# Attention value products: one round of 512 columns for each group of four tiles, in place of two rounds of 256

## What was changed

Each group's value products are issued once over all 512 queries, behind the second score, in place of once over 256 queries behind the second score and once behind the fourth. The wait for the exponentials of the group, the order of accumulation and the count of the semaphore are otherwise the same.

```diff
-            def values_product(b, q, half):
+            def values_product(b, q):
 
                 g, t = q // T, q % T
                 u = UNITS * b + g
-                if half == 0:
-                    if t == 0:
-                        pe.wait_ge(s_vst, u + 1)
-                        pe.wait_ge(s_oev, u)
-                    pe.wait_ge(s_exp, TILES * UNITS * b + G * (q + 1))
-                own = bass.ts(half, S // 2)
+                if t == 0:
+                    pe.wait_ge(s_vst, u + 1)
+                    pe.wait_ge(s_oev, u)
+                pe.wait_ge(s_exp, TILES * UNITS * b + G * (q + 1))
                 for j in range(G):
-
-                    last = nc.tensor.matmul(pv_ps[32 * j:32 * j + 32, own], v_st[:, g, t, j, :],
-                                            probs[:, q % 4, j, own], start=(t == 0 and half == 0),
-                                            stop=(t == T - 1 and half == 1), skip_group_check=True)
-                if half:
-                    last.then_inc(s_pv, 1)
+                    last = nc.tensor.matmul(pv_ps[32 * j:32 * j + 32, :], v_st[:, g, t, j, :], probs[:, q % 4, j, :],
+                                            start=(t == 0), stop=(t == T - 1), skip_group_check=True)
+                last.then_inc(s_pv, 1)
@@ def quad
-                    if q:
-                        values_product(b, q - 1, half)
-                    elif not first:
-                        values_product(b - 1, QUADS - 1, half)
+                    if half == 0 and q:
+                        values_product(b, q - 1)
+                    elif half == 0 and not first:
+                        values_product(b - 1, QUADS - 1)
@@ behind the last quad
-            for half in range(2):
-                values_product(B - 1, QUADS - 1, half)
+            values_product(B - 1, QUADS - 1)
```

## The computation

```python
qh = _split_heads(layer_norm(q, ln_q_g, ln_q_b) @ w_q.T)
kh = _split_heads(layer_norm(k, ln_k_g, ln_k_b) @ w_k.T)
vh = _split_heads(layer_norm(v, ln_v_g, ln_v_b) @ w_v.T)
scores = jnp.einsum('bhqp,bhkp->bhqk', qh, kh) / jnp.sqrt(jnp.float32(P_S))
attn = jax.nn.softmax(scores, axis=-1)
ctx = jnp.einsum('bhqk,bhkp->bhqp', attn, vh)
ctx = ctx.transpose(0, 2, 1, 3).reshape(b, q_l, H_S)
out = ctx @ w_fc.T + b_fc
return q + out
```

## Baseline

| what | before |
|---|---|
| time, median of 3 runs | 289.34 us (288.68 to 289.8) |
| span of the profiled execution | 287.6 us |
| TensorE matmul busy | 275.5 us (96%) |
| VectorE busy | 212.8 us (74%) |
| ScalarE busy | 194.5 us (68%) |
| L720 (value products) in the chain of waits | 25% of the span |
| L720 instructions from 145 to 190 us | 232 |
| L720 instructions from 235 to 270 us | 200 |
| granted TensorE clock after 100 us | 1.00 |

### One profiled run, no edit

How to read it: one execution, slowest core, us unless ns; L and a number is a source line. 1 busy time by engine, 2 the same in 40 slices (tenths; PEclk the granted TensorE clock), 3 DMA queues, 4 the chain that set the end, 5 groups by cost and what they waited for, 6 DMA issues and landing times.

```text
span 287.6 us, 6153 instructions
## 1 busy us (share of the span) xinstructions
PE 275.5 (96%) x1828; PEld 107.8 (37%) x1828; DVE 212.8 (74%) x292; ACT 194.5 (68%) x364; POOL 73.5 (26%) x127
## 2 busy tenths in 40 slices
PE   8698997899899999999999999999999999999995
PEld 3355563734333233332333333233332333323384
DVE  4889794769978777787877878787787878735056
ACT  2286784682677777777777777777877777697700
POOL 9223654361721020202102020210206062020052
PEclk9999999799999999999999999999999999999999
DMA  7767998696645134140514415342341531112346
GB/s 217 249 232 280 289 314 302 203 309 228 220 114 148 67 103 121 52 140 32 160 42 126 132 41 153 93 159 55 112 125 48 145 115 39 38 39 80 113 149 215
DMA packets 31153, 41.71 MB, mean 145 GB/s; under 512 B 4256, under 2 KB 23968, under 8 KB 31136
## 3 DMA queue, kind: packets, MB, share of 16 engines
q1 hardware_dynamic: 31136, 41.50, 45.9%
HBM read 22.32 MB, written 18.97 MB: 144 GB/s over the span
## 4 chain that ended last, share of the span: by engine, by line
PE 76%; issue 7%; DVE 5%; DMA 4%; SPq 4%; POOL 1%; ACT 1%; POOLq 0%; ACTq 0%; DVEq 0%
PE ps L720 25%; PE ps L705 23%; PE ps L681 18%; PE ps L735 4%; DMA q_rows<-parts 3%; DVE neg_max L546 2%; PE ps L637 2%; DMA bias<-b_fc 2%; SPq L175 1%; PE ps L657 1%; SPq L171 1%; POOL parts L305 1%; PE ps L630 1%; DVE rest L538 1%; PE ps L690 1%
## 5 line engine op out<-in xcount | busy, mean ns | idle before, releaser
L546 DVE TENSOR_REDUCE neg_max<-ps 128x2 f32<-128x1024 f32 x128 | 155.8, 1224 | 41.0 <-PE ps L681 40.9
L468 ACT ACTIVATE probs<-ps 128x512 f32<-128x512 f32 x256 | 139.1, 595 | 40.3 <-PE ps L705 39.4
L681 PE MATMUL ps<-ks,qs 96*128 96x512 bf16 x256 | 95.4, 381 | 1.4 <-DVE neg_max L546 1.1
L705 PE MATMUL ps<-qs,ks 99*128 99x512 bf16 x256 | 96.4, 384 | 0.1
L720 PE MATMUL ps<-probs,v_st 128*32 128x256 f32 x1024 | 81.6, 391 | 0.0
L705 PEld LDWEIGHTS ps<-qs,ks 99*128 99x128 bf16 x256 | 23.9, 97 | 61.1 <-ACT probs L468 45.9
L322 POOL TENSOR_TENSOR m_parts<-neg_max,zeros 128x16 bf16<-128x16 f32 x16 | 3.6, 222 | 147.3 <-DVE neg_max L546 147.3
L720 PEld LDWEIGHTS ps<-probs,v_st 128*32 128x32 f32 x1024 | 20.2, 108 | 53.7 <-issue 52.3
L681 PEld LDWEIGHTS ps<-ks,qs 96*128 96x128 bf16 x256 | 24.7, 98 | 21.4 <-DVE neg_max L546 4.8
L305 POOL TENSOR_TENSOR parts<-rest,parts 128x512 bf16<-128x512 f32 x16 | 18.2, 1156 | 34.1 <-ACT parts L413 34.1
L400 ACT ACTIVATE lnT<-ps,lnc 128x512 f32<-128x512 f32 x24 | 16.9, 780 | 10.0 <-PE ps L630 10.0
(11 more groups left out here) (46 smaller groups left out, 151.3 us busy)
## 6 DMA issues: line engine op xcount, KB each, us to landing
qs<-q_rows SPq DMA_DIRECT2D x16, 384.0 KB, 4.1
ks<-k_rows SPq DMA_DIRECT2D x16, 384.0 KB, 4.7
unit_out<-o_sb SPq DMA_DIRECT2D x16, 256.0 KB, 2.0
q_rows<-parts SPq DMA_DIRECT2D x8, 384.0 KB, 3.6
k_rows<-parts SPq DMA_DIRECT2D x8, 384.0 KB, 3.1
cin<-context SPq DMA_DIRECT2D x4, 512.0 KB, 4.4
q_rows<-parts SPq DMA_DIRECT2D x8, 256.0 KB, 3.5
k_rows<-parts SPq DMA_DIRECT2D x8, 256.0 KB, 3.4
```

The source lines that it names most:

```text
L468: nc.scalar.activation(probs[:, q % 4, s % G, :], score_bank(m, last)[0], ACT.Exp, scale=SCALE)\
L546: nc.vector.tensor_reduce(neg_max[:, g, 2 * h:2 * h + 2, t], scores, AX.X, ALU.max, negate=True).then_inc(s_red, 1)
L681: r = nc.tensor.matmul(bank[:, j % 2, :], qs[0:ROWS, g, j, bass.ts(t, P)], ks[0:ROWS, g, j, :], start=True, stop=True)
L705: nc.tensor.matmul(bank, ks[0:ROWS + MROWS, g, j, bass.ts(t, P)], qs[0:ROWS + MROWS, g, j, :], start=True, stop=True).then_inc(s_st, 1)
```

## Expected

The prediction took TensorE to bound the stage before, and a loop through ScalarE after. Its terms, +4.5 us ordinary groups, +2 us last groups, -0.2 us end switch, stood behind 294.5 us, 8 times in 10 between 287 and 300.

## Measured

Run time went up by 0.9%.

The kernel after takes 291.92 us (median of 4 runs, 291.12 to 292.71) against 289.01 us (288.31 to 289.8) for the kernel before in the same comparison: a ratio of 1.009, 95% interval 1.0059 to 1.0122. The ratio is an estimate over the runs and not the quotient of the two medians, which is 1.010. The change makes the kernel 2.9 us slower: a small loss, but clear of noise. The forecast was 294.5 us.

The account below looks back on a forecast made before the run.

Parts of the forecast that it names:

- the loop: Ordinary groups: score, two exponentials, second score, value round with two score banks take 3.09 us, or 3.18 with a weight-load surcharge.
- 0.09 us of weight load at the score that waits for ScalarE: Score after a wait in ordinary groups: probably pays the switch's 0.09 us for loading weights, raising 3.09 to 3.18 us.
- The term of 4.5 us: Ordinary groups: removed TensorE time returns as waits, about +0.08 us on some 56 groups, +4.5 us.
- The last groups were put at +2 us: Last six groups, four score banks: a long value round delays the third score, 0.38 us a group, +2 us.
- the long round was reckoned at 0.43 us more: 512-column value round: two passes per column group, about 0.57 + 0.43 = 1.00 us.
- - 0.2: End of the attention: one switch less gives 0.2 us back.
- The rival of the prediction: Ordinary groups: ScalarE wait shorter, TensorE stays the bound, 0.23 us off 56 groups, 276 us; faster overall 0.19.
- TensorE's own work: Ordinary groups: falls from 3.10 to about 2.87 us a group with one switch less.

## Looking back

### Why the direction was right and the loss was put too high

**The main cause: the freed TensorE time turned into waits for ScalarE.** One round of 512 columns took 1.00 us against two of 0.57 us with a switch each, and TensorE's busy time in the value products fell by 13.4 us. But four score products now stand in one run, there are two score banks, and the second score of a group needs the last exponential of the group before. Score, two exponentials, second score, maximum product, value round make a loop: 0.42 us until the exponential starts, 1.09 for two exponentials, 0.05 back to TensorE, 0.23 + 0.31 to the value round, 1.00 for it, 3.10 us. TensorE's own work had been 2 x 1.55 = 3.10 us. With each of the first two maximum products of a group moved ahead of the score beside it, which takes one of them out of the loop, the kernel with the long round took 283.01 us in place of 291.92, and 0.9783 of before (0.974 to 0.9827). The same move on the kernel with two rounds gave 288.83 us, 0.9998 of before (0.9973 to 1.0023). So the gain was there, and the loop held it back.

**Why it ended slower and not equal.** The attention is 3.2 us longer in the trace of the kernel after. At each of three changes of batch the first score waits for one exponential more than it needs; between two short rounds that cost 0.02 us (1.57 us for the half, 123.64 to 125.21 us in the trace before, in place of 1.55), inside the run of four scores 0.44 us. With that wait relaxed by one, the attention went from 198.0 to 196.7 us, so 1.3 us of the loss. In the last groups, with four banks and no maximum products, the exponentials set the pace, and ScalarE runs dry behind a long round: 1.07 us from the round of the last batch's ninth group to the end, of which 0.64 came back with the value products of the seven groups behind the ninth in two rounds again. The ordinary groups lose about 0.7 us together: four of them take 12.58 us (146.46 to 159.04 in the trace after) in place of 12.53 (133.10 to 145.63 in the trace before), in 14 units. That adds up to 3.1 of the 3.2 us. In the times the two small parts can't be told from noise: the kernel after took 291.92 us, with the wait at the change of batch relaxed 291.22, and with the last groups in two rounds besides 290.80. Their sizes come from the traces.

**The step that failed: 0.09 us of weight load at the score that waits for ScalarE.** The prediction read 0.31 - 0.22 = 0.09 us at the switch to the value products as weights loaded with nothing to hide under, and charged the same again to the score that comes after a wait. That made the loop 3.18 us, and 4.5 us on 56 groups. The trace of the kernel after has 3.10 us. A score that had waited, at 161.60 us, is followed by its maximum product at 161.83, 0.23 us later, where unhindered ones are 0.22 apart; the 0.09 us appears only at the switch itself, from that product to the value round at 162.14. The mechanism, the loop, was right, and without the surcharge it gave 3.09 us. The term of 4.5 us measured 0.7. The Trainium skill has a reason that would fit, in "TensorE: Matmul & The Clock Gate", section "Architectural detail: the array is 16× 32×32, not 1× 128×128": "MATMUL can begin before LDWEIGHTS completes". The 0.23 us agree with it, though no run here separates the weight load from the product. And the Trainium skill's "TensorEngine Tiling (Array Packing)", section "Key Properties", states that a change of the tiling mode, here from the whole array to sets of 32 columns, drains the engine. The 0.09 us that stand only at the switch agree, though no run here shows the drain itself.

**The other terms.** The last groups were put at +2 us, 0.38 us for each of six, and took 1.07 us in the traces. The charge for one group was right, the number of groups was not. Of the seven groups from the ninth of the last batch to the one before the last value round, four became 0.34 to 0.43 us longer, and the three in which an output product stands did not (0.24 us shorter, 0.02 longer, 0.17 shorter). The three changes of batch, 1.3 us, were not in the forecast at all, though the line that waits could be read in the code. That this omission made up for part of the 4.5 us was luck. Two sums were loose: the long round was reckoned at 0.43 us more than the short one, where two times 595 - 391 ns give 0.41 (it measured 1.00 us all the same); and the terms add up to 4.5 + 2 - 0.2 = 6.3 us, while the time given was 5.2 us above before.

**The rival of the prediction,** TensorE staying the bound, with 276 us: it did not hold in this order of products. With each maximum product ahead of its score, 2.89 us a group was reached in two groups of four, near the 2.87 us that the prediction reckoned for TensorE's own work. The group with the transpose of the maximum rows took 3.05 us in place of 3.27, as much of a gain. The first group of a unit stayed at 3.10 us, because the value round then waits for the copy that frees its one bank.

### What to carry to other kernels

Before work is taken off an engine that has no gap, write down the loop through the other engines that the new order makes, instruction by instruction, from one score bank's use to the next, with the lengths of a timeline; the gain ends where that loop is as long as the engine's old work. Then look at what is independent and stands inside that loop: here one maximum product, moved ahead of the score that waits, brought 8.9 us. A wait that is one stricter than needed can hide while another engine's work covers it (0.02 us here) and show when that cover moves away (0.44 us), so count such waits at every loop boundary that the change touches.

### What the runs showed of the hardware

In the kernel after, a matmul that had waited for ScalarE was not seen to be slowed by its weights: its successor came 0.23 us later, against 0.22 us in an undisturbed row, though its weight load (0.10 us in the records) began at the same moment as the product. At the step from bf16 products over 128 columns of the array to fp32 products over sets of 32 the successor came 0.31 us later, 0.09 us more, the same for rounds of 256 and of 512 columns. The number format alone does not cost that: in the trace before, from two bf16 scores to an fp32 output product over all 128 columns it is 0.44 us, two steps of 0.22 (263.30 to 263.74 us). The load of that output product's weights began 0.21 us ahead of it, though, and that of a value round's begins with the round, so these rows do not separate the switch of columns from the load of its weights.
